# Another square for VectorE, and pair marks and hidden biases moved by a tile, in the first block of a graph layer

**Trace summary.** The page is one execution under the profiler, slowest core; times in us unless marked ns, Lnnn a source line. Parts: engine busy times, 40 slices in busy tenths (PEclk is TensorE's granted clock), DMA queues, the critical chain, the costliest instruction groups (busy, mean ns, idle before and its releaser), DMA issues.

```text
span 923.1 us, 6373 instructions
## 1 busy us (share of the span) xinstructions
PE 913.8 (99%) x2460; PEld 433.7 (47%) x2460; DVE 847.4 (92%) x459; ACT 815.5 (88%) x341; POOL 186.9 (20%) x84
## 2 busy tenths in 40 slices
PE   8999999999999999999999999999999999999997
PEld 4554444444444444444444444444444444455545
DVE  6889999999899989999899898989989898998974
ACT  6989988989898998989899699897989789996981
POOL 0000000083001900046000640008300091001901
PEclk9999999999999999999999999999999999999999
DMA  9999897889797898879888789887998879887500
GB/s 344 405 425 423 344 392 302 327 315 332 294 339 286 310 335 320 287 283 337 323 305 320 280 311 338 312 288 285 338 326 299 321 280 332 319 305 277 201 23 25
DMA packets 40897, 281.73 MB, mean 305 GB/s; under 512 B 2976, under 2 KB 19616, under 8 KB 25376
## 3 DMA queue, kind: packets, MB, share of 16 engines
q1 hardware_dynamic: 32368, 276.77, 80.1%
q10 hardware_dynamic: 8496, 4.52, 1.6%
HBM read 277.09 MB, written 4.19 MB: 305 GB/s over the span
## 4 chain that ended last, share of the span: by engine, by line
PE 89%; SPq 4%; DMA 2%; issue 1%; ACT 1%; DVE 1%; POOL 0%; POOLq 0%; DVEq 0%
PE accT L828 76%; PE accT L839 10%; SPq L279 2%; DMA ring<-adj_tiles 2%; SPq L276 2%; PE turned L873 1%; PE last_acc L839 1%; ACT ring L412 1%; DVE pair_mark L568 0%; ACT ring L416 0%; DVE ring L549 0%; PE turned L891 0%; DVE hid L514 0%; ACT hid L375 0%; POOL rstd L359 0%
## 5 line engine op out<-in xcount | busy, mean ns | idle before, releaser
L828 PE MATMUL accT<-ring,hid 128*128 128x512 f32 x1792 | 772.5, 592 | 2.3 <-ACT hid L375 1.3
L828 PEld LDWEIGHTS accT<-ring,hid 128*128 128x128 f32 x1792 | 339.0, 190 | 423.9 <-issue 420.8
L416 ACT ACTIVATE ring<-ring 128x4096 f32<-128x4096 f32 x121 | 435.6, 3617 | 26.6 <-DVE ring L519 23.6
L412 ACT ACTIVATE ring<-ring 128x4096 f32<-128x4096 f32 x84 | 303.1, 3609 | 44.7 <-DVE ring L549 41.6
L568 DVE SCALAR_TENSOR_TENSOR pair_mark<-ring 128x4096 bf16<-128x4096 f32 x60 | 265.1, 4418 | 27.9 <-issue 21.6
L519 DVE SCALAR_TENSOR_TENSOR ring<-ring 128x4096 f32<-128x4096 f32 (+2 forms) x57 | 183.2, 3222 | 11.2 <-DMA ring<-adj_tiles 10.8
L549 DVE TENSOR_SCALAR ring<-ring 128x4096 f32<-128x4096 f32 x84 | 190.1, 2285 | 0.7 <-DMA ring<-adj_tiles 0.7
L266 POOL TENSOR_TENSOR neg_mean<-moments,pool_const 128x8 f32<-128x8 f32 x7 | 15.1, 2156 | 690.6 <-DVE moments L616 690.6
L575 DVE TENSOR_TENSOR marks<-marks,pair_mark 128x4096 bf16<-128x4096 bf16 x60 | 137.5, 2292 | 2.0
L839 PE MATMUL accT<-ring,hid 128*128 128x512 f32 (+1 forms) x256 | 104.2, 540 | 0.0
L839 PEld LDWEIGHTS accT<-ring,hid 128*128 128x128 f32 x256 | 45.0, 191 | 35.5 <-issue 31.3
(11 more groups left out here) (66 smaller groups left out, 209.3 us busy)
## 6 DMA issues: line engine op xcount, KB each, us to landing
ring<-adj_tiles SPq DMA_DIRECT2D x121, 2048.0 KB, 7.8
ring<-adj_tiles SPq DMA_DIRECT2D x27, 512.0 KB, 13.9
x_sb<-x SPq DMA_DIRECT2D x8, 512.0 KB, 9.0
hid<-xT_tiles SPq DMA_DIRECT2D x15, 256.0 KB, 14.2
out<-norm_sb ACTq DMA_DIRECT2D x7, 512.0 KB, 8.6
ring<-adj_tiles SPq DMA_DIRECT2D x2, 256.0 KB, 4.1
hid<-xT_tiles ACTq DMA_DIRECT2D x1, 256.0 KB, 3.5
out<-norm_sb ACTq DMA_DIRECT2D x1, 256.0 KB, 2.3
```

Source lines behind the costliest of these rows:

```text
L412: nc.scalar.activation(ring[:, t % R, :, :], ring[:, t % R, :, :], ACT.Square).then_inc(act_squared, 1)
L416: nc.scalar.activation(ring[:, t % R, :, :], ring[:, t % R, :, :], ACT.Tanh).then_inc(filtered, 1)
L828: last = nc.tensor.matmul(accT[:, parity, a, :], hid[:, t, c * D:(c + 1) * D], ring[:, t % R, c, a * BANK:(a + 1) * BANK], start=(t == 0 a ...
```

**Timings so far.**

| what | value |
|---|---|
| time, median of 3 runs | 924.8 us (924.7 to 924.89) |
| the profiled execution's own time | 924.88 us |
| its span in the profile | 923.1 us |
| TensorE busy | 913.8 us, 99% |
| VectorE busy | 847.4 us, 92% |
| ScalarE busy | 815.5 us, 88% |
| share of the chain that ended last on TensorE | 89% |
| mean DMA rate | 305 GB/s |

**Computes.**

```python
def gnn(h, adj, simlar, W_proj, b_proj, W_gcn, b_gcn):      # called with simlar = adj
    sim = tanh(adj * simlar)
    filt = sim * (adj > 0)
    new_adj = filt with all but the T largest of each row set to 0
    h2 = tanh(h @ W_proj + b_proj)
    return relu(new_adj @ (h2 @ W_gcn) + b_gcn)

out = layernorm(x + gnn(x, adj, adj, W_proj, b_proj, W_gcn, b_gcn))
```

**Change tried.** In the first block VectorE squares tile 9 as well, in place of ScalarE. The pair of tiles (2, 3) is marked behind tile 5 instead of 4; (6, 7) behind tile 8 instead of 10, where (4, 5) is already; (10, 11) behind tile 13 instead of 14; every addition directly follows its mark. The hidden biases and tanhs of groups (10, 11), (12, 13) and (14, 15) go behind tiles 9, 10 and 12 instead of 8, 9 and 11. Inside one tile's step the order stays: the tile's own operation, then the hidden bias, then the marks.

```diff
-FIRST_DVE_SQUARES = (0, 1, 2, 5, 7, 11)
+FIRST_DVE_SQUARES = (0, 1, 2, 5, 7, 9, 11)
...
-        FINISHED_BEHIND = {1: (2, 1), 4: (5, 1), 5: (6, 2), 7: (8, 2), 8: (10, 2), 9: (12, 2), 11: (14, 2)}
+        FINISHED_BEHIND = {1: (2, 1), 4: (5, 1), 5: (6, 2), 7: (8, 2), 9: (10, 2), 10: (12, 2), 12: (14, 2)}
...
-        FIRST_MARK = {3: 1, 4: 3, 8: 5, 10: 7, 12: 9, 14: 11, 15: 13}
-        FIRST_ADD = {5: 3, 8: 5, 10: 7, 12: 9, 14: 11, 15: 13}
+        FIRST_MARK = {3: (1,), 5: (3,), 8: (5, 7), 12: (9,), 13: (11,), 15: (13,)}
...
-                        if t in FIRST_MARK:
-                            mark_pair(b, FIRST_MARK[t])
-                        if t in FIRST_ADD:
-                            add_pair(b, FIRST_ADD[t])
+                        for pair in FIRST_MARK.get(t, ()):
+                            mark_pair(b, pair)
+                            add_pair(b, pair)
```

**After the run.** Run time went up by 1.2%.

| kernel | median | runs | ratio, 95% interval |
|---|---|---|---|
| before | 924.75 us | 924.46 to 924.89, 4 runs | |
| changed | 935.79 us | 935.24 to 936.54, 4 runs | 1.012 [1.0103, 1.0138] |

The change costs 11.0 us. The profiled execution took 935.38 us, with a span of 933.6 us against 923.1.

A forecast was written before the change was run, and what follows sets the result against it. TensorE was taken to bound the kernel where the change acts. 9.9 us of standing less a 0.9 us wait gave net 9.0; 924.8 + 9.0 + 1.5 = 935.3 us. Predicted: 935.2 us, range 933.2 to 937.2.

The forecast's parts named there:

- slow restart: TensorE after its idle: if it restarts as slowly as at the kernel's start, about 1.5 us more is lost.
- old wait: TensorE ahead of tile 10 in the first block: its 0.9 us wait for that tile's tanh goes.
- this gate: Hidden product 14 waits for hidden bias (10, 2) on VectorE: TensorE stands from 74.45 to 84.4, 9.9 us.
- Time lost in the first block stays lost: After the first block nothing makes TensorE wait, so its lost time there is not regained.
- ScalarE's saved square: Tile 9's square, 3.6 us off ScalarE, buys nothing more, since ScalarE then runs ahead of a delayed TensorE.

**Why the prediction was right, and what it did not see.**

**The main cause is one wait of TensorE.** Ahead of hidden product 14 it waits until the bias of hidden group 10 is done, and the changed program puts on VectorE two marks, two additions and the square of tile 9, 17.8 us of work, ahead of that bias. The bias ended at 83.99 us, and TensorE, free since 74.65, went on at 84.13: 9.5 us of standing. With 1.7 us for a slow restart and 1.1 us less for an old wait that goes, that is the loss of about 10 us in the trace. The prediction named this gate and gave 9.9 us, with the bias ending at 84.4; it ended 0.4 us sooner, as VectorE began the two marks at 64.88 us, not at 65.4. 935.2 us was forecast and 935.8 us measured. (Waits in this part are read between starts of products; the view of waits lists them 0.1 to 0.2 us shorter.) Three runs show the gate. With the bias alone put behind tile 8 the wait was gone and the kernel took 930.6 us; with pair (6, 7) alone marked behind tile 10 again it shrank to 2.5 us, at 928.7 us; with only TensorE's order changed, products 14 and 15 behind tile 8, the kernel took 929.3 us, with VectorE as late as in the changed kernel.

**Time lost in the first block stays lost.** This held: the first block ends 10.25 us later than before, and the last product starts 10.25 us later.

**The forecast that the old wait ahead of tile 10 would go** held too; it was worth 1.1 us, where 0.9 was put in. That ScalarE's saved square buys nothing held as well: ScalarE stood 9.7 us waiting for the square of tile 9, and its tanh of that tile was done at 86.5 us, while TensorE wanted it at 94.5.

**The slow restart** was put at 1.5 us, carried over from the kernel's start. It was 1.7 us: products 14 and 15 took 3.47 us against 1.79, at a granted clock of 0.50 (1.2 GHz). The working behind the 1.5 is loose: six products of the start took 2.74 us, which at the 0.27 us of each of the next three would be 1.6, so these rows give 1.1 us. The windows show a clock of 1.00 there, but this is no reading, as the trace's record of the clock begins only at 4.25 us. The Trainium skill, "TensorE: Matmul & The Clock Gate", in "Part 1: The HAM clock gate", has the clock gate of the array at 1.2 GHz when idle and at 2.4 GHz when busy, with no level between; the trace agrees, with 0.50 in the windows from 78 to 86 us and 1.00 from 88 us on; windows in which the level changes read between the two.

**The nearness of the total is partly luck.** The terms were off by 0.2 to 0.4 us each and not all to one side: the stall 0.4 too long, the restart 0.2 too short, the wait that goes 0.2 too small. Their net, 10.5 us, stands beside 10.25 in the trace and 11.0 between the medians.

**VectorE works in program order**, which the sum took for granted: the bias started at 82.77 us, as the square that began at 78.43 ended, though its product had been ready since the products behind tile 5, at about 59 us. The Trainium skill, "TensorE: Matmul & The Clock Gate", in "Architectural detail: the array is 16× 32×32, not 1× 128×128", calls VectorE and ScalarE strictly first in, first out; the trace agrees with this start at 82.77.

**What the prediction did not see** lies behind the gate and did not change the total. The marks and the square also make tile 9 late: with only the bias back, TensorE waited 4.4 us for its tanh and then ran 5.1 us at half clock. The earlier mark of pair (10, 11) delays tile 14: with bias and mark (6, 7) back the kernel still took 926.7 us, 1.9 more than before, and with this mark back too 925.05 us, which is not told apart from the 924.8 of before. In the changed kernel these costs are hidden, since TensorE is some ten microseconds behind. They are not terms to be added to the 11.0 us: undoing the bias alone gives back 5.2 us, undoing mark (6, 7) alone 7.1, both together 9.1.

**A bias one tile later is not costly by itself.** Moving only the biases of groups 10 to 13 a tile later in the kernel before left it at 924.9 against 924.8 us, with a wait of 0.6 us for a bias that ended at 74.83 us, just late. What costs is the bias behind a heavy stretch of VectorE. The square of tile 9 is part of that stretch: with pair (6, 7) alone marked behind tile 10 again the bias started 2.1 us later than in this run (75.75 against 73.61 us), since the square takes 4.42 us where the positive part alone takes 2.29.

What stays open: of the 11.0 us between the medians the trace explains the 10.25 of the profiled executions' last product; the rest, 0.7 us, is of the size by which executions of one kernel differ here (935.24 to 936.54 us). The extra square of tile 9 was neither added alone nor taken out alone, so its own share of the 11.0 us is not shown; in the company of the moves that remain when bias (10, 2) and the marks of (6, 7) and (10, 11) are all back in place it gains nothing that can be measured. Why the granted clock fell in one short wait and not in another is open too.

**What to carry to other kernels.**

Before a small operation is moved behind large ones on an in-order engine, look up who counts on it: here a bias of 1.2 us gated a product of TensorE that reuses its PSUM banks, and the 17.8 us put ahead of it became 9.5 us of standing on the engine that bounds the kernel. The remedy can lie on either side, the gating operation earlier or the gated one later. Undo such moves in combinations, since each hides the cost of the next.

**What the runs showed of the hardware.**

Whether a short wait costs TensorE its clock is not told by its length alone. With pair (6, 7) alone marked behind tile 10 again, a wait of 2.5 us ahead of hidden products 14 and 15 (74.6 to 77.1 us) had the granted clock fall to 0.50, and the products took 3.45 us in place of 1.79; a wait of 2.8 us ahead of the same products, in the kernel with TensorE's order changed (81.5 to 84.3 us), left it at 1.00, and they took their usual time. In both, the view of waits lists none for TensorE between 10 us and this one. And a longer wait need not cost more afterwards: after 9.5 us in the changed kernel the slow work lost 1.7 us, after 4.4 us with the bias alone put back (83.5 to 87.9 us) it lost 2.5 us, with the clock at 0.50 until about 93.0 us.
